# A state-space loop's sums without folds on GpSimd, two of eight products with C moved from VectorE to GpSimd, and bf16 matmuls in eight more turns of an attention

## The chip, the cores and the metric

The kernel runs on all eight cores of one Trainium2 chip, each with an eighth of the batch (8 of 64 sequences of 128 positions by 128 channels); no core talks to another. The metric is the device time in microseconds (us) of the slowest core. Five engines work at once on a core: PE (TensorE), DVE (VectorE), ACT (ScalarE), POOL (GpSimd) and SP, which issues the DMAs. Each runs its own list of instructions in order, and waits on semaphores.

## The reference, cut to what matters

A decoder of two layers: attention, cross-attention and experts; then state-space, cross-attention and experts. The change sits in the state-space part (twice per layer call, with two sets of norms) and in the cross-attention behind it.

```python
def step(h, ins):                                  # h: [batch, 256 channels, 16 states]
    d_t, B_t, C_t, u_t = ins
    dA = jnp.exp(d_t[:, :, None] * A)
    h = h * dA + (d_t * u_t)[:, :, None] * B_t[:, None, :]
    y = jnp.einsum('bds,bs->bd', h, C_t)
    return (h, y)
...
y = ys.transpose(1, 0, 2) + xm * D_ssm
y = y * jax.nn.silu(res)
return y @ out_w.T + out_b
...
out1 = mb(rmsnorm(x, norm1_w)); x1 = x + out1      # mb: the block with the steps above
out2 = mb(rmsnorm(x1, norm2_w)); out2 = memory_attend(out2, ...)
return x1 + out2
```

Behind it `L1_xattn_ref` is a plain cross-attention of 16 heads over 77 keys.

## The kernel before

`states` runs eight bodies: four groups of two sequences (N = 256 positions side by side) through the first block, then the same four through the second (V = 8). A body handles 256 channels in two halves h of 128 partitions and 16 states. Two states of one half are a unit u (CH = 2, a tile of 128 x 512), the two halves of the same two states are pair c, so a body has 16 units in 8 pairs. For a pair:

- ACT's `decays` makes exp(delta * A) into a PSUM bank, one of three (RING), so it may be three units ahead of the scans.
- POOL's `push` makes drive * B for both units in one instruction of 128 x 1024, up to four pairs ahead (PUSHES = 8 units).
- DVE's `scan` runs the recurrence of one unit into PSUM (`state_ps`), and `weigh` multiplies both units with the rows of C into `part` in SBUF (room for two pairs, PARTS = 4 units).
- POOL's `fold` adds the two states of the pair's first unit (128 x 256), three pairs behind its pushes (FOLD_BEHIND = 6 units).
- PE's `sum_states` adds the parts into `y_ps` by matmuls with the identity: one for the folded unit, two for the other. The sums of pair c - 1 stand in turn c of the body.

Between these stand other pieces, at fixed turns c. PE: `project_bc` of the next body at c = 1, `project_delta` of the next and `project_out` of the last body at c = 2, `turn_x` at 4, `project_u` at 5, `project_z` at 6 (for the body after next). ACT: two SiLUs at c = 0, `copy_bc` at the end of c = 2, `softplus_parts` and `softplus_log` at 3. DVE: `gate_y` of the last body at c = 0 (between the pair's product and the next scans), `add_out` and `log1p` (three operations on SBUF tiles) at 4. POOL: `deltas` of the next body at c = 7, behind its push and fold. Bodies 5 to 7 carry the memory read of the second block besides, bodies 6 and 7 also projections of the cross-attention as guests.

`cross_attention` then takes 32 turns n, each with four fp32 transposes of probabilities and 16 small matmuls with the values; turns 6 to 15 (all before the second group of four sequences) hold one wide bf16 matmul of 128 x 512 into the bank that the transposes overwrite (`keep_warm`, whose result nobody reads).

## Time and profile before

| | us |
|---|---|
| median of 3 runs | 682.34 (675.27 to 684.88) |
| the profiled execution | 680.01 |
| its slowest core, 1: span | 678.2, mean granted clock of TensorE 0.919 |
| the other cores' spans | 670.0 to 675.6 |
| the state-space loop on core 1 (first to last scan) | 242.1 to 519.4 |
| cross-attention behind it | 519 to 599 |

The profile shows one execution on the slowest core. Busy time counts an engine's own instructions; matmuls overlap, so PE's is an upper view. An fp32 matmul of the program stands as two records (passes). A timeline row of several instructions gives the time from the start of the first to the end of the last. A releaser is the instruction whose end set the semaphore that was waited for last.

### The profile page before, as it was taken

The numbers are of one execution on the slowest core, as the hardware profiler recorded it, in microseconds if no ns is written. First come the engines' busy times: TensorE is split into PE (matmuls) and PEld (weight loads), VectorE is DVE, ScalarE is ACT, GpSimd is POOL, SyncE is SP. The second block draws the span as 40 slices with busy tenths as digits, with TensorE's granted clock in tenths as the row PEclk, the third lists the DMA queues.
The fourth block names the chain that finished last, engine by engine and source line by source line (L and its number), as shares of the span: only waits on it lengthen the run. The fifth ranks groups of instructions, "written<-read, shape, count | busy, mean of one in ns | idle before, by whom it ended". The sixth has DMA issues, their size and how long they took to land. (4 is left out here: it accounts for less than half of the span.)

```text
span 678.2 us, 12060 instructions; the slowest of 8 cores (670.0 to 678.2 us)
## 1 busy us (share of the span) xinstructions
PE 542.2 (80%) x4017; PEld 353.3 (52%) x4017; DVE 544.6 (80%) x977; ACT 408.6 (60%) x985; POOL 388.9 (57%) x354
## 2 busy tenths in 40 slices
PE   3799987769798858776878676959687899979994
PEld 1355655326465545454655454746465656645563
DVE  2556887896675698999999999899999636987886
ACT  1566844136454775767676767666766576646562
POOL 3547145533233287878787999677995242224442
PEclk9789996779799979999889999789889887999998
DMA  6820001000000263973728170814300000000000
GB/s 157 254 58 2 2 3 32 1 0 1 2 1 1 69 182 91 267 205 125 172 97 202 50 218 34 205 43 144 106 1 0 3 1 1 3 2 1 1 17 16
DMA packets 20240, 47.02 MB, mean 69 GB/s; under 512 B 6579, under 2 KB 9476, under 8 KB 19410
## 3 DMA queue, kind: packets, MB, share of 16 engines
q1 hardware_dynamic: 20178, 46.25, 24.6%
q8 instruction: 32, 0.52, 0.3%
q14 instruction: 30, 0.25, 0.1%
HBM read 45.46 MB, written 0.79 MB: 68 GB/s over the span
## 5 line engine op out<-in xcount | busy, mean ns | idle before, releaser
L2851 POOL TENSOR_TENSOR ss_push<-ss_b_all,ss_drive 128x1024 f32<-128x1024 f32 x64 | 150.5, 2353 | 9.6 <-DVE ss_drive L2230 9.0
L2698 DVE TENSOR_TENSOR_SCAN ss_state_ps<-ss_decay_ps,ss_push 128x512 f32<-128x512 f32 x128 | 150.0, 1217 | 5.6
L2548 ACT ACTIVATE ss_decay_ps<-ss_delta,ss_neg_a 128x254 f32<-128x254 f32 x256 | 109.4, 468 | 47.9 <-DVE ss_state_ps L2698 43.5
L2709 DVE TENSOR_TENSOR ss_part<-ss_state_ps,ss_c_all 128x1024 f32<-128x1024 f32 x64 | 78.3, 1224 | 8.6 <-PE ss_y_ps L2335 6.6
L2331 PE MATMUL ss_y_ps<-ss_folded_part,w_first_ident 128*128 128x256 f32 x128 | 45.3, 438 | 36.3 <-POOL ss_folded_part L2863 36.2
L2335 PE MATMUL ss_y_ps<-ss_part,w_first_ident 128*128 128x256 f32 x256 | 70.1, 399 | 0.0
L2863 POOL TENSOR_TENSOR ss_folded_part<-ss_part 128x256 f32<-128x256 f32 x64 | 46.9, 732 | 27.1 <-DVE ss_part L2709 26.9
L2335 PEld LDWEIGHTS ss_y_ps<-ss_part,w_first_ident 128*128 128x128 f32 x256 | 51.8, 204 | 10.3 <-issue 2.3
L2063 POOL TENSOR_TENSOR em_hid_low<-em_hid,em_hid_high 128x512 f16<-128x512 f32 x24 | 27.8, 1161 | 50.2 <-ACT em_hid_high L1804 50.1
L2331 PEld LDWEIGHTS ss_y_ps<-ss_folded_part,w_first_ident 128*128 128x128 f32 x128 | 22.2, 206 | 51.4 <-POOL ss_folded_part L2863 48.3
L2063 POOL TENSOR_TENSOR gm_hid_low<-gm_hid,gm_hid_high 128x512 f16<-128x512 f32 x24 | 27.7, 1157 | 34.4 <-ACT gm_hid_high L1804 34.1
L539 ACT ACTIVATE ca_probs<-ca_scores,ca_neg_max 128x128 f32<-128x128 f32 x128 | 36.5, 388 | 14.1 <-DVE ca_neg_max L605 12.0
L1938 DVE SCALAR_TENSOR_TENSOR em_hid<-em_up_ps,w_moe_b_d_up_b,em_act_gate 128x512 f32<-128x512 f32 x32 | 23.7, 747 | 25.5 <-PE em_up_ps L1663 13.9
L1023 ACT ACTIVATE xa_probs<-xa_score,xa_neg_max 128x77 f32<-128x77 f32 x128 | 30.9, 336 | 15.8 <-DVE xa_neg_max L1068 11.2
L1796 ACT ACTIVATE em_act_gate<-em_gate_ps,w_moe_b_d_gate_b 128x512 f32<-128x512 f32 x32 | 21.9, 685 | 27.8 <-PE em_gate_ps L1663 27.5
L1796 ACT ACTIVATE gm_act_gate<-gm_gate_ps 128x512 f32<-128x512 f32 x32 | 19.1, 598 | 20.1 <-PE gm_gate_ps L1663 19.9
L1936 DVE TENSOR_TENSOR gm_hid<-gm_up_ps,gm_act_gate 128x512 f32<-128x512 f32 x32 | 21.9, 686 | 11.1 <-PE gm_up_ps L1663 10.6
L605 DVE TENSOR_REDUCE ca_neg_max<-ca_scores 128x4 f32<-128x512 f32 x32 | 21.8, 683 | 8.9 <-PE ca_scores L437 8.7
L1075 DVE COPY xa_probsT<-xa_pT 77x512 f32<-77x512 f32 x20 | 13.7, 685 | 18.7 <-PE xa_pT L931 18.7
L1804 ACT CAST gm_hid_high<-gm_hid 128x512 f16<-128x512 f32 x32 | 19.7, 614 | 11.3 <-DVE gm_hid L1936 11.2
L2287 PE MATMUL ss_side<-ss_xT,ss_w_tap 128*128 128x256 f32 x96 | 26.4, 411 | 0.0
L1804 ACT CAST em_hid_high<-em_hid 128x512 f16<-128x512 f32 x32 | 19.5, 611 | 7.4 <-DVE em_hid L1938 7.4
(441 smaller groups left out, 1535.5 us busy)
## 6 DMA issues: line engine op xcount, KB each, us to landing
ss_b_all<-bc_dram SPq DMA_DIRECT2D x32, 512.0 KB, 10.4
ss_c_all<-bc_dram SPq DMA_DIRECT2D x32, 512.0 KB, 11.5
w_moe_d_gate<-d_gate SPq DMA_DIRECT2D x1, 1024.0 KB, 10.5
w_moe_d_up<-d_up SPq DMA_DIRECT2D x1, 1024.0 KB, 13.1
...
```

The source lines that it names most:

```text
L539: last = nc.scalar.activation(probs[:, u % 2, hg, :], scores[:, n % SCORES, kn * hg:kn * hg + kn], ACT.Exp, bias=neg_max[:, n % SCORES, hg ...
L1023: last = nc.scalar.activation(probs[:, n % 2, hg, :], scores[n % SCORES][:, KV * hg:KV * hg + KV], ACT.Exp, bias=neg_max[:, n % SCORES, hg ...
L1796: nc.scalar.activation(act_gate[:, k % 2, :], gate_ps[:, k % 2, :], ACT.Silu, **bias).then_inc(activated, 1)
L1804: nc.scalar.copy(hid_high[:, k % SLOTS, :], hid[:, k % 4, :]).then_inc(hid_high_ok, 1)
L2063: nc.gpsimd.tensor_tensor(hid_low[:, k % SLOTS, :], hid[:, k % 4, :], hid_high[:, k % SLOTS, :], ALU.subtract).then_inc(hid_low_pool, 1)
L2331: last = nc.tensor.matmul(y_ps[:, h, 0:N], const["ident"][:], folded_part[:, (folds(g, u) - 1) % 2, :], start=False, stop=False)
L2335: last = nc.tensor.matmul(y_ps[:, h, 0:N], const["ident"][:], part[:, u % PARTS, i, :], start=False, stop=u == UNITS - 1 and i == CH - 1)
L2548: last = nc.scalar.activation(seq(decay_at(n)[:, i, :]), seq(delta[:, slot, h, :]), ACT.Exp, scale=neg_a[:, h, CH * c + i:CH * c + i + 1])
L2698: nc.vector.tensor_tensor_scan(flat(state_ps[:, n % SLOTS]), flat(decay_at(n)), flat(push_all[:, n % PUSHES]), 0.0, ALU.mult, ALU.add).the ...
L2709: nc.vector.tensor_tensor(part[:, first:first + 2], state_ps[:], rows, ALU.mult).then_inc(weighted, 1)
L2851: nc.gpsimd.tensor_tensor(push_all[:, first:first + 2], rows, drive[:, slot].unsqueeze(2).to_broadcast([128, 2, CH, N]), ALU.mult).then_in ...
L2863: nc.gpsimd.tensor_tensor(folded_part[:, k % 2, :], part[:, u % PARTS, 0, :], part[:, u % PARTS, 1, :], ALU.add).then_inc(part_folded, 1)
```

## The change

In `states` the folds go. Pairs 0 and 4 (POOL_PAIRS, the first and the fifth) are scanned into a new SBUF tile `pool_state`, one buffer for both; POOL multiplies it with C in place (`weigh` of POOL), in turn c + 3, behind that turn's push; PE adds all four states' products by four matmuls with the identity (`sum_pool_states`), two turns behind those of the other pairs, at the end of turns 3 and 7. The scans of such a pair wait until PE has summed the previous one (`pool_summed`). For the other six pairs DVE multiplies as before, and PE adds both units by two matmuls each. `open_sums` holds what starts a body's sums. In `cross_attention` the bf16 matmul stands in turns 6 to 23; the tile `v` is laid out without unused columns (its memsets write 1024 columns each, before 1280), which makes room; waits on `weighted` count 6 per body, and `pool_weighted` 2.

```diff
-            if 6 <= n < UNITS:
+            if 6 <= n < UNITS + 8:
                 keep_warm(nc, const, turn_bank(n)[:].rearrange("p (h t) -> p h t", h=HG), 1)
...
-    FOLDED, FOLD_BEHIND = tuple(range(0, UNITS, 2)), 6
+    POOL_PAIRS, SUM_BEHIND, POOL_BEHIND = (0, 4), 2, 3
+    SHARED = len(POOL_PAIRS)
+    OWN = PAIRS - SHARED
...
-    folded_part = sb("folded_part", [128, 2, N])
+    pool_state = sb("pool_state", [128, 2, CH, N])
...
+    own = lambda g, c: OWN * g + c - sum(1 for p in POOL_PAIRS if p < c)
+    shared = lambda g, c: SHARED * g + POOL_PAIRS.index(c)
+    part_of = lambda g, u: 2 * (own(g, u // 2) % (PARTS // 2)) + u % 2
...
         def sum_states(g, slot, u):
...
-            if u in FOLDED:
-                pe.wait_ge(part_folded, folds(g, u))
-                last = nc.tensor.matmul(y_ps[:, h, 0:N], const["ident"][:], folded_part[:, (folds(g, u) - 1) % 2, :], start=False, stop=False)
-            else:
-                pe.wait_ge(weighted, n // 2 + 1)
...
+            pe.wait_ge(weighted, own(g, u // 2) + 1)
+            for i in range(CH):
+                last = nc.tensor.matmul(y_ps[:, h, 0:N], const["ident"][:], part[:, part_of(g, u), i, :], start=False,
...
+        def sum_pool_states(g, c):
+
+            pe.wait_ge(pool_weighted, shared(g, c) + 1)
+            for h in range(2):
                 for i in range(CH):
...
+                    last = nc.tensor.matmul(y_ps[:, h, 0:N], const["ident"][:], pool_state[:, h, i, :], start=False, stop=False)
+            last.then_inc(pool_summed, 1)
...
+                        if c == 1 and u % 2 == 0:
+                            open_sums(g)
+                        if c - 1 not in POOL_PAIRS:
+                            sum_states(g, slot, u)
...
+                if c - 1 - SUM_BEHIND in POOL_PAIRS:
+                    sum_pool_states(g, c - 1 - SUM_BEHIND)
                 if more and c == 1:
                     project_bc(g + 1, 1 - slot)
...
-            after(dve, weighted, (n - SLOTS) // 2 + 1)
+            if u // 2 in POOL_PAIRS:
+                after(dve, pool_summed, shared(g, u // 2))
+                dst = pool_state[:, u % 2]
+            else:
+                after(dve, weighted, own(g, u // 2))
+                dst = state_ps[:, u % SLOTS]
...
-                weigh(g, c)
+                if c not in POOL_PAIRS:
+                    weigh(g, c)
...
+        def weigh(g, c):
+
+            pool.wait_ge(scanned, UNITS * g + 2 * c + 2)
+            pool.wait_ge(c_in[g % 2][c // (PAIRS // BC_PARTS)], 16 * (g // 2) + 16)
+            rows = c_rows(g % 2)[:, CH * c:CH * c + CH].unsqueeze(1).to_broadcast([128, 2, CH, N])
+            nc.gpsimd.tensor_tensor(pool_state[:], pool_state[:], rows, ALU.mult).then_inc(pool_weighted, 1)
+
+        def push_and_weigh(g, slot, c):
 
             push(g, slot, c)
-            behind = UNITS * g + 2 * c - FOLD_BEHIND
-            if behind >= 0:
-                fold(behind // UNITS, behind % UNITS)
+            if c - POOL_BEHIND in POOL_PAIRS:
+                weigh(g, c - POOL_BEHIND)
```

How the lists of instructions change, in a body without guests. The names after "waits" are those under which semaphores were first made; numbers are used again by later phases, so most of them tell nothing here. L2335 and L2337 are matmuls of `sum_states`, L2331 the one on a folded unit, L2346 those of `sum_pool_states`.

PE, turns 2 and 3, before: `project_delta`, `project_out`, then the sums of pair 2.

```order
L2316 MATMUL ss_side<-ss_rank,w_ssm_s_dt 128x256 [waits ca_resid,ss_rank_ok]
L2317 MATMUL ss_side<-ss_rank,w_ssm_s_dt 128x256
L2353 MATMUL ss_out_ps<-w_ssm_s_out_b,w_first_ones_row 128x128 [waits ca_first_free2,ca_first_q]
L2355 MATMUL ss_out_ps<-w_ssm_s_out,ss_y 128x128 x2
...
L2331 MATMUL ss_y_ps<-ss_folded_part,w_first_ident 128x256 [waits ss_part_folded]
L2335 MATMUL ss_y_ps<-ss_part,w_first_ident 128x256 [waits ca_high_k_ok]
L2335 MATMUL ss_y_ps<-ss_part,w_first_ident 128x256
```

PE, the same place now: the sums of pair 2, then those of pair 0.

```order
L2320 MATMUL ss_side<-ss_rank,w_ssm_s_dt 128x256 [waits ca_y_done,ss_rank_ok]
L2321 MATMUL ss_side<-ss_rank,w_ssm_s_dt 128x256
L2363 MATMUL ss_out_ps<-w_ssm_s_out_b,w_first_ones_row 128x128 [waits ca_first_free1,ca_first_free3]
L2365 MATMUL ss_out_ps<-w_ssm_s_out,ss_y 128x128 x2
...
L2337 MATMUL ss_y_ps<-ss_part,w_first_ident 128x256 [waits ca_first_k]
L2337 MATMUL ss_y_ps<-ss_part,w_first_ident 128x256
L2337 MATMUL ss_y_ps<-ss_part,w_first_ident 128x256 [waits ca_first_k]
L2337 MATMUL ss_y_ps<-ss_part,w_first_ident 128x256
L2346 MATMUL ss_y_ps<-ss_pool_state,w_first_ident 128x256 [waits ss_pool_weighted]
L2346 MATMUL ss_y_ps<-ss_pool_state,w_first_ident 128x256 x3
```

Pair 2 has four matmuls where it had three, and four more of pair 0 stand behind them, ahead of all that turn 4 holds.

DVE, pairs 3 and 4, before: the products with C (L2709) behind each pair's scans, then `add_out` and the three operations of `log1p`.

```order
L2709 TENSOR_TENSOR ss_part<-ss_state_ps,ss_c_all 128x1024 [waits ca_first_k,ca_low_ok]
L2698 SCALAR_TENSOR_TENSOR ss_state_ps<-ss_decay_ps,ss_push 128x512 [waits ca_high_k_ok,ca_high_ok,ca_split_ok] x2
L2709 TENSOR_TENSOR ss_part<-ss_state_ps,ss_c_all 128x1024 [waits ca_first_k,ca_maxed,ca_low_ok]
L2726 TENSOR_TENSOR ss_x<-ss_out_ps,r_x 128x256 [waits ca_first_free3]
L2684 SCALAR_TENSOR_TENSOR ss_conv<-ss_conv,ss_drive 128x512 [waits ca_var_ok]
L2686 SCALAR_TENSOR_TENSOR ss_conv<-ss_drive,ss_conv 128x512 [waits ca_aggr]
L2689 SCALAR_TENSOR_TENSOR ss_drive<-ss_log,ss_conv 128x512 [waits ca_rstd_ok,ca_aggr]
```

DVE, the same place now.

```order
L2729 TENSOR_TENSOR ss_part<-ss_state_ps,ss_c_all 128x1024 [waits ca_first_q,ca_high_k_ok]
L2718 SCALAR_TENSOR_TENSOR ss_pool_state<-ss_decay_ps,ss_push 128x512 [waits ss_pool_summed,ca_low_ok,ca_high_ok] x2
L2746 TENSOR_TENSOR ss_x<-ss_out_ps,r_x 128x256 [waits ca_first_free2]
L2699 SCALAR_TENSOR_TENSOR ss_conv<-ss_conv,ss_drive 128x512 [waits ca_aggr]
L2701 SCALAR_TENSOR_TENSOR ss_conv<-ss_drive,ss_conv 128x512 [waits ca_parts]
L2704 SCALAR_TENSOR_TENSOR ss_drive<-ss_log,ss_conv 128x512 [waits ca_var_ok,ca_parts]
```

Pair 4's product is gone from DVE, and its scans wait for `pool_summed`.

POOL, turn 7, before: the body's last push, a fold, and `deltas`.

```order
L2851 TENSOR_TENSOR ss_push<-ss_b_all,ss_drive 128x1024 [waits ca_low_ok,ca_stat]
L2863 TENSOR_TENSOR ss_folded_part<-ss_part 128x256 [waits ca_first_k,ca_high_k_ok]
L2228 TENSOR_TENSOR ss_delta<-ss_drive,ss_delta 128x512 [waits ss_relu_ok,ca_out_ok]
L2230 TENSOR_TENSOR ss_drive<-ss_delta,ss_u_in 128x512 [waits ca_parts]
L2851 TENSOR_TENSOR ss_push<-ss_b_all,ss_drive 128x1024 [waits ca_low_ok,ca_stat,ca_normed]
```

POOL, the same place now.

```order
L2872 TENSOR_TENSOR ss_push<-ss_b_all,ss_drive 128x1024 [waits ca_high_k_ok,ca_resid]
L2880 TENSOR_TENSOR ss_pool_state<-ss_pool_state,ss_c_all 128x1024 [waits ca_q_bias_ok,ca_high_k_ok]
L2231 TENSOR_TENSOR ss_delta<-ss_drive,ss_delta 128x512 [waits ss_relu_ok,ca_rstd_ok]
L2233 TENSOR_TENSOR ss_drive<-ss_delta,ss_u_in 128x512 [waits ca_stat]
L2872 TENSOR_TENSOR ss_push<-ss_b_all,ss_drive 128x1024 [waits ca_high_k_ok,ca_resid,ca_scale_ok]
```

The product of pair 4 stands where a fold stood, behind the same push and ahead of `deltas`.

## Rows read from the trace of the kernel before

**Rows 1.** The page: busy time of each engine, its share, instructions.
```profile
PE 542.2 (80%) x4017; PEld 353.3 (52%) x4017; DVE 544.6 (80%) x977; ACT 408.6 (60%) x985; POOL 388.9 (57%) x354
```

**Rows 2.** Stretches: PE, PEld, DVE, ACT, POOL busy, clock, DMA share, GB/s.
```profile
343.30:376.10 32.80, 25.64 (x105) 17.96 (x104) 31.67 (x29) 24.03 (x57) 27.51 (x21) 0.95 0.51 128
376.10:409.70 33.60, 24.50 (x105) 16.74 (x104) 32.43 (x31) 23.97 (x57) 31.36 (x30) 1.00 0.43 129
568.00:586.00 18.00, 18.00 (x303) 12.64 (x301) 15.75 (x39) 14.05 (x52) 6.92 (x7) 1.00 0.01 4
```

**Rows 3.** Waits of DVE, 282 to 523: us in total, times, longest.
```profile
DVE ss_part L2709 <- PE ss_y_ps L2335: 3.8, 3, 3.0
```

**Rows 4.** Groups by line, 282 to 523: busy us, mean ns | idle before.
```profile
L2698 DVE TENSOR_TENSOR_SCAN ss_state_ps<-ss_decay_ps,ss_push 128x512 f32<-128x512 f32 x110 | 128.8, 1216 | 4.5
L2709 DVE TENSOR_TENSOR ss_part<-ss_state_ps,ss_c_all 128x1024 f32<-128x1024 f32 x56 | 68.5, 1224 | 5.7 <-PE ss_y_ps L2335 3.8
L2684 DVE SCALAR_TENSOR_TENSOR ss_conv<-ss_conv,ss_drive 128x512 f32<-128x512 f32 x6 | 6.9, 1148 | 0.0
L2863 POOL TENSOR_TENSOR ss_folded_part<-ss_part 128x256 f32<-128x256 f32 x56 | 41.1, 734 | 25.8 <-DVE ss_part L2709 25.5
```

**Rows 5.** DVE's timeline in body 4, pairs 2 to 4 and `log1p`: start, us.
```profile
385.37 2.35 DVE L2698 TENSOR_TENSOR_SCAN ss_state_ps<-ss_decay_ps,ss_push 128x512 f32<-128x512 f32 x2
387.76 1.22 DVE L2709 TENSOR_TENSOR ss_part<-ss_state_ps,ss_c_all 128x1024 f32<-128x1024 f32 x1
389.11 2.35 DVE L2698 TENSOR_TENSOR_SCAN ss_state_ps<-ss_decay_ps,ss_push 128x512 f32<-128x512 f32 x2
...
392.85 2.35 DVE L2698 TENSOR_TENSOR_SCAN ss_state_ps<-ss_decay_ps,ss_push 128x512 f32<-128x512 f32 x2
395.23 1.22 DVE L2709 TENSOR_TENSOR ss_part<-ss_state_ps,ss_c_all 128x1024 f32<-128x1024 f32 x1
396.37 0.41 DVE L2726 TENSOR_TENSOR ss_x<-ss_out_ps,r_x 128x256 f32<-128x256 f32 x1
396.70 1.37 DVE L2684 SCALAR_TENSOR_TENSOR ss_conv<-ss_conv,ss_drive 128x512 f32<-128x512 f32 x1
398.10 1.09 DVE L2686 SCALAR_TENSOR_TENSOR ss_conv<-ss_drive,ss_conv 128x512 f32<-128x512 f32 x1
```

**Rows 6.** ACT's timeline in the same body: a unit's decays, then `copy_bc`.
```profile
387.82 0.87 ACT L2548 ACTIVATE ss_decay_ps<-ss_delta,ss_neg_a 128x254 f32<-128x254 f32 x2 [0.24 <-DVE ss_state_ps L2698]
...
388.89 0.35 ACT L2512 COPY ss_rank<-ss_side 64x256 f32<-64x256 f32 x1
```

**Rows 7.** PE's timeline in the same body, turns 2 to 4.
```profile
389.30 0.70 PE L2316 MATMUL ss_side<-ss_rank,w_ssm_s_dt 64*128 64x256 f32 x2 [1.22 <-ACT ss_rank L2512]
...
390.36 0.48 PE L2353 MATMUL ss_out_ps<-w_ssm_s_out_b,w_first_ones_row 1*128 1x128 f32 x2
...
392.37 0.60 PE L2331 MATMUL ss_y_ps<-ss_folded_part,w_first_ident 128*128 128x256 f32 x2
392.81 1.03 PE L2335 MATMUL ss_y_ps<-ss_part,w_first_ident 128*128 128x256 f32 x4
```

**Rows 8.** POOL's timeline in the same body, turn 7.
```profile
395.15 2.37 POOL L2851 TENSOR_TENSOR ss_push<-ss_b_all,ss_drive 128x1024 f32<-128x1024 f32 x1
397.48 1.17 POOL L2863 TENSOR_TENSOR ss_folded_part<-ss_part 128x256 f32<-128x256 f32 x1
```

**Rows 9.** All instructions of L2684: duration in ns, min/median/max; first, last start.
```profile
L2684 DVE SCALAR_TENSOR_TENSOR ss_conv<-ss_conv,ss_drive x8: 692/1102/1366, 235.5 to 470.7; 128x512 f32<-128x512 f32 x8
```

**Rows 10.** DVE and POOL in body 7: a small operation beside a push.
```profile
484.70 2.35 POOL L2851 TENSOR_TENSOR ss_push<-ss_b_all,ss_drive 128x1024 f32<-128x1024 f32 x1
...
485.85 1.22 DVE L193 TENSOR_TENSOR ss_halves<-ss_stats 128x2 f32<-128x2 f32 x1
```

**Rows 11.** PE in cross-attention: a wide bf16 matmul, then the transposes.
```profile
548.60 0.38 PE L205 MATMUL xa_pT<-r_causal,r_ident 128*128 128x512 bf16 x1
548.82 0.60 PE L931 MATMUL xa_pT<-w_first_ident,xa_probs 128*77 128x128 f32 x4
```

More of the change, by code:

```diff
@@ L777, in cross_attention @@
     normed_x, weighted, scanned = (end.sems[n] for n in ("normed", "weighted", "scanned"))
[L778 removed]
+    gated, remembered, activated, pool_weighted = (end.sems[n] for n in ("gated", "remembered", "activated", "pool_weighted"))
     def sb(name, shape, dtype=F32):
@@ L1187, in gpsimd @@
         tail, _ = yield lead
-        add_parts(("q", 0, 1))
-        tail(-4)
-        add_parts(("q", 0, 2))
-        tail(-3)
-        add_parts(("q", 0, 3))
-        tail(-2)
+        for hg in range(1, HG):
+            add_parts(("q", 0, hg))
         tail(0)
@@ L2216, in source @@
         return (later["x1"] if v >= NG else x), G * (v % NG)
-    folds = lambda g, u: len(FOLDED) * g + sum(1 for f in FOLDED if f <= u)
+    own = lambda g, c: OWN * g + c - sum(1 for p in POOL_PAIRS if p < c)
+    shared = lambda g, c: SHARED * g + POOL_PAIRS.index(c)
+    part_of = lambda g, u: 2 * (own(g, u // 2) % (PARTS // 2)) + u % 2
+    sums = lambda g, u: 2 * own(g, u // 2) + u % 2 + 1
     def decay_at(n):
@@ L2498, in silus @@
             nc.scalar.activation(gate[:, g % GATES], gate[:, g % GATES], ACT.Silu).then_inc(gates_ok, 1)
-            after(act, summed, UNITS * (g - 2) + 2 if g >= 2 else 0)
+            after(act, summed, sums(g - 2, 1) if g >= 2 else 0)
             after(act, drive_ok, g - 1)
@@ L2703, in weigh @@
             dve.wait_ge(scanned, n + 2)
-            if c % (PAIRS // BC_PARTS) == 0:
+            if c % (PAIRS // BC_PARTS) == 0 or c - 1 in POOL_PAIRS:
                 dve.wait_ge(c_in[g % 2][c // (PAIRS // BC_PARTS)], 16 * (g // 2) + 16)
-            after(dve, summed, n + 2 - PARTS)
-            first = n % PARTS
+            after(dve, summed, 2 * own(g, c) + 2 - PARTS)
+            first = part_of(g, 2 * c)
             rows = c_rows(g % 2)[:, CH * c:CH * c + CH].unsqueeze(1).to_broadcast([128, 2, CH, N])
@@ L2711, in gate_y @@
         def gate_y(g, slot):
-            dve.wait_ge(summed, UNITS * g + UNITS)
+            dve.wait_ge(summed, sums(g, UNITS - 1))
             dve.wait_ge(gates_ok, g + 1)
```

63 lines of the change are left out of this document (25 added, 38 removed).

## The prediction

> **What bounds the kernel now.** I read the page's busy times first: PE and DVE are both busy for 80% of the span [rows 1], which says nothing of a stage. The stretches do: in two bodies of the state-space loop (each from the end of one body's last scan to the next one's) DVE is busy 31.67 of 32.80 us and 32.43 of 33.60, POOL 27.5 to 31.4, PE 24.5 to 25.6 and ACT 24 [rows 2]. So DVE sets the loop's pace. The waits say the same: over seven bodies DVE lost 3.8 us to PE's sums, in three places, one of them 3.0 us [rows 3]. Nearly all of DVE's time is scans (1.22 us) and products with C (1.22 us) [rows 4], and a pair comes every 3.74 us (389.11 to 392.85) [rows 5]. In the cross-attention's second half it is PE that never rests: 18.00 of 18.00 us at the full 2.4 GHz [rows 2].
>
> **The change, part by part.**
>
> *Two products leave DVE.* Without the product a pair costs DVE its scans, 2.35 to 2.38 of the 3.74 us [rows 5]: 1.36 less, 2.7 per body. Scanning into SBUF instead of PSUM is not in the trace; I take the same 1.17 us a scan, and allow 0.1 either way, 3 us over 32 scans.
>
> *POOL's load.* The product on POOL has the form of a push, 128 x 1024 out of two SBUF operands, 2.35 to 2.37 us [rows 8]; four folds of 0.73 [rows 4] would give 2.9 as the upper bound. I take the push. Two of these, 4.7 us, replace eight folds, 5.9 us, and POOL no longer waits 25.8 us for products [rows 4]. POOL doesn't become the bound.
>
> *PE's load.* Eight matmuls more per body. A matmul is two passes; the two of the fold take 392.37 to 392.81, so 0.22 each [rows 7], 0.44 a matmul and 3.5 us a body. PE has some 7 us free [rows 2]. What counts is where they stand.
>
> *A new wait at pair 4.* Its scans need the one `pool_state`, which is free once PE has summed pair 0. PE does that at the end of turn 3, behind `project_delta`, `project_out` and pair 2's sums. Follow body 4. The scans of pair 2 end at 387.72 [rows 5]; ACT's next decays wait for this, then it copies rank, to 389.24 [rows 6]; `project_delta` starts at 389.30, `project_out` at 390.36, and pair 2's sums at 392.37 [rows 7]. All of this hangs on the scans' end and stays. Then pair 2 needs eight passes (before six) and pair 0 eight: 16 x 0.22 = 3.5, to 395.9, and 0.1 for the signal. DVE would be at pair 4's scans at 392.85 [rows 5]. It waits 3.2 us, more than the two products give. Behind DVE's wait stand pair 4's scans and everything else of the body. The bounds: 0, if PE reached pair 2 earlier than these rows show, to 6.5 more where PE's clock is low.
>
> *A new collision at `log1p`.* POOL's product for pair 4 starts when that pair's scans end, as its push of turn 7 (free to start when pair 3 is scanned, 3.9 us ahead) is over by then. DVE goes on to `add_out` (0.33 us from start to start) and then to operations on two SBUF tiles. Such an operation doesn't run beside POOL: L2684 began at 396.70, POOL's push ended at 397.52, and L2684 took 1.37 us [rows 5, 8], where its shortest takes 0.69 [rows 9]; the fold behind it took 1.17 instead of 0.73 [rows 4, 8]; an operation on two elements took 1.22 us and ended just as a push did [rows 10]. So L2684 waits 2.35 - 0.33 = 2.0 us for the product. Today it pays 1.15 - 0.69 = 0.46 on average [rows 4]. Added: 1.5 us, in the seven bodies with a `log1p`. Bounds: 0, if both run side by side, to 2.0.
>
> The Trainium skill speaks against the change here: SBUF — State Buffer, section Who interferes with whom, says that a VectorE instruction with two SBUF inputs and a GpSimd instruction that reads SBUF exclude each other, whoever comes second waiting for the whole of the first. The trace agrees, with the 1.37 us above. By that rule the sum is the one below, and without it the seven bodies would give back 10.5 us.
>
> *At the body's start* the third unit's decays stand behind ACT's SiLUs, and DVE comes 1.4 us sooner: 0.2 us a body, an estimate.
>
> Body by body: bodies 1 to 4 change by -2.7 + 3.2 + 1.5 + 0.2 = +2.2, together +8.8. Body 0 has no `project_out` (2.0 us less in front of the sums, 390.36 to 392.37 [rows 7]): 0. Bodies 5 and 6 have a further four passes in `project_out`: +3.1 each, 6.2. Body 7 has no `log1p` and no `project_delta`, but guests on PE: +0.8. Sum +15.8. Core 1, the slowest, had a wait of 3.0 us for PE in one of these bodies [rows 3], which the new one covers: +12.8 there; the others get the full sum, and come to the same 691.
>
> *Eight wide bf16 matmuls.* From one such matmul to the transposes behind it are 0.22 us [rows 11]. PE is full there [rows 2], so 8 x 0.22 = +1.7. Nothing to regain: the clock of that stretch is 1.00 [rows 2]. Bounds 0 (all of it in waits) to 3.5 (at 1.2 GHz).
>
> *At nothing:* SP's waits for both counters (they concern the body before last), `v`'s layout (same elements, shorter memsets, POOL has room), ACT's changed waits (reached a body ago). If POOL had no room, the memsets' time would count.
>
> Sum on the profiled execution: 680.0 + 12.8 + 1.7 = 694.5. The median of the runs is 2.3 above that execution, which gives 696.8. I say 696.
>
> **The rivals.**
>
> *Only the collision.* PE gets to pair 0's sums in time. For it: PE has 7 us free. Against it: the chain from 387.72 to 392.37 is ACT's and PE's own. Then 8 x -2.7 + 7 x 1.5 + 1.7 = -9.4: 673.
>
> *Only the wait.* POOL's product and `log1p` run side by side, or `log1p` gets in first. Then 10.5 less: 685.5.
>
> *DVE remains the bound, with neither.* The other side: 8 x -2.7 + 1.7 = -19.9: 662, faster. It decides if the sums of pair 0 are done 5.1 us after pair 2's scans (387.72 to 392.85), for which PE would have to start them by 391.1; it starts them at 394.1.
>
> *The low clock falls on the new chain.* PE is now waited for, in turns 2 and 3 and again in turn 7, where pair 4's sums end 0.2 us before the next body needs the buffer. The mean clock of a body is 0.95 to 1.00 [rows 2]. One stretch at 1.2 GHz doubles PE's 6.5 us between rank and scan: +6.5 each. Two of them: 709; one: 702. Against it: PE has less idle time in the new order.
>
> **How the numbers follow.** Both waits, as summed: 0.45, 690 to 702. Only the wait: 0.17. Only the collision: 0.10. Neither: 0.08. Low clock: 0.20. The forecast is the first. The range 673 to 707 leaves out "neither" and part of the low clock's, some 0.15. A measurement of this kernel tells some 2% from no change: below 668.7 or above 696.0. Slower: half of the first and the low clock, 0.43. Faster: "neither", 0.07. The same: 0.50.
>
> **What would show it.** Bodies without guests should take 35 us, not 33. DVE should wait some 3 us for PE (L2346) ahead of pair 4's scans in six or seven bodies; L2699, the first of `log1p`, should take 2.5 us or more with POOL's L2880 beside it; L2880 should take 2.35. The second half of the cross-attention should be 1.7 us longer. A body of 30 us would mean that neither wait came; one of 32, that one did. The forecast is wrong if DVE's waits for `pool_summed` are short, or if L2699 stays near 1.1 us.

## The result, and the profile after

The changed kernel took 708.46 us (median of 4 runs, 706.61 to 714.33), the kernel before in the same runs 680.89 (675.27 to 684.88): 1.0426 times as long, with an interval of 1.0354 to 1.0498. It is slower by 4.3%, and above the top of the range (707). The longest of the four, 714.33, had one die at a lower clock (0.885, where the other cores had some 0.92); the interval goes by the three others, 706.61 to 709.88. The profiled execution took 706.61.

The spans of the cores are 698.8 to 704.8, and the page is of core 2. Its busy times first, which answer to [rows 1]:

```profile
span 704.8 us, 12214 instructions; the slowest of 8 cores (698.8 to 704.8 us)
...
PE 578.5 (82%) x4153; PEld 384.7 (55%) x4153; DVE 539.2 (77%) x961; ACT 410.2 (58%) x985; POOL 380.8 (54%) x306
```

DVE has lost work (544.6 to 539.2) and share, PE has gained 36 us of busy time. Of these, 136 more records of 0.22 would explain 30; more passes at the low clock can be the rest. The stretches show where it lies. Two bodies from scan end to scan end, then turns 6 to 15 and 17 to 24 of the cross-attention (PE, PEld, DVE, ACT, POOL busy, then granted clock, DMA share, GB/s), in the kernel after:

```profile
351.03:386.53 35.50, 27.38 (x121) 19.95 (x120) 30.96 (x28) 24.22 (x56) 26.72 (x16) 1.00 0.42 120
386.53:425.30 38.77, 32.23 (x121) 23.39 (x120) 30.97 (x28) 24.28 (x56) 29.56 (x25) 0.87 0.39 110
564.63:590.31 25.68, 22.48 (x267) 14.14 (x271) 15.27 (x34) 18.68 (x57) 11.27 (x12) 0.93 0.01 2
592.34:605.86 13.52, 13.52 (x218) 9.35 (x214) 10.44 (x25) 10.50 (x39) 3.47 (x3) 1.00 0.01 3
```

and the same two stretches of the cross-attention in the kernel before, core 1 (they begin where ScalarE starts a turn's exponentials, one turn ahead of PE: what is called turns 17 to 24 here holds PE's turns 16 to 23, in which the eight new matmuls stand):

```profile
533.58:565.64 32.06, 28.73 (x263) 17.57 (x267) 15.36 (x34) 18.89 (x58) 12.29 (x12) 0.72 0.01 1
568.47:580.59 12.12, 12.12 (x211) 8.52 (x206) 10.25 (x24) 10.28 (x40) 3.46 (x3) 1.00 0.01 3
```

Three things are to be seen. A body at the full clock takes 35.50, not 32.85 [rows 2], and DVE idles in 4.5 us of it. A body whose mean clock is 0.87 takes 3.3 more, with the same instructions and the same DVE time. In the cross-attention the eight wide matmuls cost 1.4 us, and the stretch ahead of them was 6.4 shorter, because the low clock that lay on it (mean 0.72) now lies elsewhere (0.93).

DVE's waits on core 2 from 277 to 520, body 1 to the start of body 7 (us in total, times, longest), to compare with [rows 3]:

```profile
DVE ss_pool_state L2718 <- PE ss_y_ps L2346: 38.0, 11, 9.3
DVE ss_state_ps L2718 <- ACT ss_decay_ps L2563: 0.6, 4, 0.2
```

The ledger of the bodies, from scan end to scan end (body 0 from the loop's first scan), in us:

| body | 0 | 1 | 2 | 3 | 4 | 5 | 6 | 7 | sum |
|---|---|---|---|---|---|---|---|---|---|
| before, core 1 | 35.1 | 32.9 | 33.2 | 32.9 | 33.5 | 35.9 | 37.7 | 36.2 | 277.3 |
| after, core 2 | 34.7 | 37.2 | 37.2 | 35.5 | 38.8 | 41.5 | 45.4 | 38.4 | 308.5 |

The loop is 31.2 longer where the forecast had 12.8; the cross-attention from turn 6 to the start of turn 31 is 5.9 shorter (56.5 to 50.6) where it had +1.7; what is behind it is 1.5 longer, and the loop starts 0.2 earlier. Together 26.6, the difference of the spans (678.2 to 704.8). Over all eight cores the loop grew from 274.1 to 306.1 on the mean.

Now one body of each kind. DVE in body 3, at the full clock, from pair 3's scans on:

```profile
362.96 2.35 DVE L2718 TENSOR_TENSOR_SCAN ss_state_ps<-ss_decay_ps,ss_push 128x512 f32<-128x512 f32 x2
365.34 1.22 DVE L2729 TENSOR_TENSOR ss_part<-ss_state_ps,ss_c_all 128x1024 f32<-128x1024 f32 x1
369.97 2.34 DVE L2718 TENSOR_TENSOR_SCAN ss_pool_state<-ss_decay_ps,ss_push 128x512 f32<-128x512 f32 x2 [3.41 <-PE ss_y_ps L2346]
372.22 0.40 DVE L2746 TENSOR_TENSOR ss_x<-ss_out_ps,r_x 128x256 f32<-128x256 f32 x1
372.54 2.74 DVE L2699 SCALAR_TENSOR_TENSOR ss_conv<-ss_conv,ss_drive 128x512 f32<-128x512 f32 x1
375.31 0.69 DVE L2701 SCALAR_TENSOR_TENSOR ss_conv<-ss_drive,ss_conv 128x512 f32<-128x512 f32 x1
```

Both new costs are in these rows: 3.41 us of waiting for PE, and 2.74 for an operation of 0.69. From 282 to 523 the latter is (busy us, mean ns | idle before):

```profile
L2699 DVE SCALAR_TENSOR_TENSOR ss_conv<-ss_conv,ss_drive 128x512 f32<-128x512 f32 x6 | 16.4, 2742 | 0.0
```

DVE and PE in body 4, where the wait at the same place is 6.67:

```profile
408.74 2.34 DVE L2718 TENSOR_TENSOR_SCAN ss_pool_state<-ss_decay_ps,ss_push 128x512 f32<-128x512 f32 x2 [6.67 <-PE ss_y_ps L2346]
```
```profile
398.65 0.70 PE L2320 MATMUL ss_side<-ss_rank,w_ssm_s_dt 64*128 64x256 f32 x2 [2.00 <-ACT ss_rank L2527]
...
400.12 0.71 PE L2365 MATMUL ss_out_ps<-w_ssm_s_out,ss_y 128*128 128x128 f32 x4
...
401.48 1.22 PE L2365 MATMUL ss_out_ps<-w_ssm_s_out,ss_y 128*128 128x128 f32 x4
402.50 3.62 PE L2337 MATMUL ss_y_ps<-ss_part,w_first_ident 128*128 128x256 f32 x8
405.91 2.69 PE L2346 MATMUL ss_y_ps<-ss_pool_state,w_first_ident 128*128 128x256 f32 x8
```

The four passes of L2365 take 0.71 and then, 1.4 us later, 1.22; pair 2's sums take 3.62 where body 3 has 1.89. PE had been idle for 2.00 us ahead of this chain, and 1.22 in the body that [rows 7] show.

Bodies 5 and 6 in the same kernel on core 1, where the clock was full in body 5:

```profile
427.12:463.80 36.68, 30.28 (x141) 22.64 (x140) 31.21 (x29) 25.19 (x59) 28.66 (x18) 1.00 0.40 116
463.80:509.17 45.37, 34.86 (x130) 24.34 (x129) 37.07 (x40) 24.82 (x53) 27.20 (x18) 0.77 0.30 94
```

**The low clock on the chain, over all cores.** The chain is what PE does from `project_delta` to the sums that DVE waits for. In the kernel before the low clock already fell on it, in 16 of the 40 bodies 1 to 5 of the eight cores, and it cost little: these bodies took 33.1 to 34.0, the others 32.8 to 33.5. Only in body 5 of core 1, with 35.9, did it cost more, and this is the wait of 3.0 in [rows 3]. The sums take 1.91 there for 1.03 in [rows 7]:

```profile
429.62 1.91 PE L2335 MATMUL ss_y_ps<-ss_part,w_first_ident 128*128 128x256 f32 x4
```
```profile
431.67 1.23 DVE L2709 TENSOR_TENSOR ss_part<-ss_state_ps,ss_c_all 128x1024 f32<-128x1024 f32 x1 [2.96 <-PE ss_y_ps L2335]
```

With the change the low clock is on the chain in 27 of the 40, and in 7 of the 8 bodies 6 (0 of 8 before). Bodies 1 to 4 take 35.5 without it and 37.2 to 40.3 with it: DVE now waits for the end of the chain even at the full clock, so what the chain loses, DVE loses too.

### The profile page after: what moved, and what is told of

Same layout as the page of the kernel before. It is cut to its first block and busy times, and to the rows that moved or that the text cites. A ratio compares the mean times of both kernels' runs of the same rounds, so it can differ in the third digit from the quotient of the medians.

```text
span 704.8 us, 12214 instructions; the slowest of 8 cores (698.8 to 704.8 us)
## 1 busy us (share of the span) xinstructions
PE 578.5 (82%) x4153; PEld 384.7 (55%) x4153; DVE 539.2 (77%) x961; ACT 410.2 (58%) x985; POOL 380.8 (54%) x306
## 5 line engine op out<-in xcount | busy, mean ns | idle before, releaser
L2718 DVE TENSOR_TENSOR_SCAN ss_state_ps<-ss_decay_ps,ss_push 128x512 f32<-128x512 f32 x96 | 113.1, 1217 | 5.7 <-ACT ss_decay_ps L2563 1.7
L2337 PE MATMUL ss_y_ps<-ss_part,w_first_ident 128*128 128x256 f32 x384 | 105.7, 419 | 12.2 <-DVE ss_part L2729 11.9
L2337 PEld LDWEIGHTS ss_y_ps<-ss_part,w_first_ident 128*128 128x128 f32 x384 | 76.8, 209 | 37.2 <-DVE ss_part L2729 22.8
L2718 DVE TENSOR_TENSOR_SCAN ss_pool_state<-ss_decay_ps,ss_push 128x512 f32<-128x512 f32 x32 | 37.4, 1209 | 43.2 <-PE ss_y_ps L2346 43.2
L2880 POOL TENSOR_TENSOR ss_pool_state<-ss_pool_state,ss_c_all 128x1024 f32<-128x1024 f32 x16 | 38.0, 2376 | 56.4 <-DVE ss_pool_state L2718 56.4
L2729 DVE TENSOR_TENSOR ss_part<-ss_state_ps,ss_c_all 128x1024 f32<-128x1024 f32 x48 | 58.8, 1224 | 1.7
L2061 POOL TENSOR_TENSOR gm_hid_low<-gm_hid,gm_hid_high 128x512 f16<-128x512 f32 x24 | 27.7, 1157 | 35.9 <-ACT gm_hid_high L1802 35.6
L1025 ACT ACTIVATE xa_probs<-xa_score,xa_neg_max 128x77 f32<-128x77 f32 x128 | 30.9, 336 | 12.2 <-DVE xa_neg_max L1070 11.6
L2346 PE MATMUL ss_y_ps<-ss_pool_state,w_first_ident 128*128 128x256 f32 x128 | 31.5, 390 | 0.0
L2291 PE MATMUL ss_side<-ss_xT,ss_w_tap 128*128 128x256 f32 x96 | 30.9, 467 | 0.0
L2346 PEld LDWEIGHTS ss_y_ps<-ss_pool_state,w_first_ident 128*128 128x128 f32 x128 | 25.6, 200 | 4.0
```

Of the source, the lines that this page charges most:

```text
L1025: last = nc.scalar.activation(probs[:, n % 2, hg, :], scores[n % SCORES][:, KV * hg:KV * hg + KV], ACT.Exp, bias=neg_max[:, n % SCORES, hg ...
L2061: nc.gpsimd.tensor_tensor(hid_low[:, k % SLOTS, :], hid[:, k % 4, :], hid_high[:, k % SLOTS, :], ALU.subtract).then_inc(hid_low_pool, 1)
L2291: last = nc.tensor.matmul(dst, w_tap[:, i, cols], xT[:, :, i:i + T], start=False, stop=i == TAPS - 1)
L2337: last = nc.tensor.matmul(y_ps[:, h, 0:N], const["ident"][:], part[:, part_of(g, u), i, :], start=False, stop=u == UNITS - 1 and i == CH - 1)
L2346: last = nc.tensor.matmul(y_ps[:, h, 0:N], const["ident"][:], pool_state[:, h, i, :], start=False, stop=False)
L2718: nc.vector.tensor_tensor_scan(flat(dst), flat(decay_at(n)), flat(push_all[:, n % PUSHES]), 0.0, ALU.mult, ALU.add).then_inc(scanned, 1)
```

## The experiments

**Each new wait by itself.** In the first kernel PE sums pair 0 in turn 2, ahead of `project_delta`, where it otherwise waits for rank. In the second, GpSimd's product of pair 4 stands behind `deltas`, so that `log1p` has gone by.

```diff
 # sums_first
-                if c - 1 - SUM_BEHIND in POOL_PAIRS:
-                    sum_pool_states(g, c - 1 - SUM_BEHIND)
+                if c in (2, 7):
+                    sum_pool_states(g, {2: 0, 7: 4}[c])
```
```diff
 # weigh_late, GpSimd
             push(g, slot, c)
-            if c - POOL_BEHIND in POOL_PAIRS:
-                weigh(g, c - POOL_BEHIND)
+            if c == POOL_BEHIND:
+                weigh(g, 0)
...
                     if c == 7:
                         deltas(pool, nc.gpsimd, g + 1, 1 - slot)
+                if c == 7:
+                    weigh(g, 4)
```

> The changed kernel with one edit: PE adds the products of pair 0 in turn 2 ahead of project_delta, in the time in which it waits for rank (2.0 us), instead of at the end of turn 3. The buffer stays single. Theory (the place of these sums behind the chain over rank and project_out is the cause): DVE's wait for them falls from 3.3 to 9.7 us a body to under 0.5 us, the time comes to 666 to 675 us, and the low-clock stretch in turns 2 and 3 no longer costs DVE anything. Rival (one buffer for two pairs is too little wherever the sums stand): above 690 us.

> The changed kernel with one edit: POOL's product of pair 4 stands behind deltas in turn 7, and so after log1p. Theory (the first operation of log1p is held up by that product for its 2.05 us over 0.69): it takes 0.7 to 1.2 us again, seven bodies give back 1.5 to 2.0 us each, 11 to 14 us in all: 694 to 698 us. Rival (the collision is hidden behind other waits): 705 to 710 us with a short L2699.

| kernel | median (runs) | against before |
|---|---|---|
| pair 0's sums first | 680.97 (10) | 1.0038, 1.0004 to 1.0072 |
| product of pair 4 late | 701.29 (4) | 1.0347, 1.0283 to 1.0412 |

With the sums first the wait is gone and bodies 2 and 3 take 32.0 us. PE in body 2 of that kernel:

```profile
317.77 1.89 PE L2346 MATMUL ss_y_ps<-ss_pool_state,w_first_ident 128*128 128x256 f32 x8
319.94 0.70 PE L2320 MATMUL ss_side<-ss_rank,w_ssm_s_dt 64*128 64x256 f32 x2 [0.28 <-ACT ss_rank L2527]
```

The eight passes lie in time that PE idled away, and the chain behind them starts as early as it did. With this one move the kernel is 27 us shorter. So one buffer for two pairs is enough where the sums stand early, and the collision is still there: L2699 took 2.47 in body 2. The total missed my 675, for two reasons that the records show: body 6 took 40.5 (below), and on five of the eight cores the low clock now fell on turns 17 to 24 of the cross-attention, which took 18.6 us there and 13.52 on the other three.

With the product late the collision is gone: L2699 took 0.68 to 0.88 (min, median, max in ns):

```profile
L2699 DVE SCALAR_TENSOR_TENSOR ss_conv<-ss_conv,ss_drive x8: 681/682/877, 234.4 to 489.3; 128x512 f32<-128x512 f32 x8
```

against, in the changed kernel,

```profile
L2699 DVE SCALAR_TENSOR_TENSOR ss_conv<-ss_conv,ss_drive x8: 693/2741/2745, 235.4 to 497.9; 128x512 f32<-128x512 f32 x8
```

That is 2.06 less in each body. Some of it comes back at the next body's start, where the scans of pair 0 wait 0.66 for pair 4's sums (0.17 in the changed kernel). Bodies 1 to 4 are 1.9 to 2.0 shorter than those of the changed kernel with as much low clock (35.2 for 37.2, 36.9 for 38.8). The total gave 7 us where I had expected 11 to 14, and 701.29 is above my 694 to 698: the low clock was on the chain in 34 of the 40 bodies 1 to 5, and body 6 took 47.2 on six cores (45.4 on six cores before this edit). The wait is left: 43.6 us in all on core 0.

```profile
DVE ss_pool_state L2718 <- PE ss_y_ps L2346: 43.6, 12, 9.3
```

**Is it the clock, and what brings it there?** The changed kernel, with eight wide bf16 matmuls on PE in the place where it waits for rank:

```diff
                 if more and c == 2:
+                    if out >= 0:
+                        ...
+                        keep_warm(nc, const, out_ps[:].rearrange("p h (b t) -> p (h b) t", t=T), 8)
                     project_delta(g + 1)
```

> The changed kernel with one edit: eight wide bf16 matmuls into the free out_ps bank ahead of project_delta, where PE sits idle 2.0 us for rank. They add nothing to what is computed and read by nobody. Theory (PE's idle time ahead of the chain lets its clock fall to 1.2 GHz in turns 2 and 3, which turns DVE's wait from 3.3 us into 5 to 9.7): the waits of the bodies come to 3 to 4.5 us each, and the time falls by 10 to 18 us to 690 to 698 us. Rival (the clock falls for another reason than this idle time): 706 to 714 us, since the extra matmuls lengthen PE's part.

Measured: 701.44 (700.99 and up, 4 runs), 1.0345 of before (1.0281 to 1.0409). In the profiled execution bodies 2 to 4 on core 0 all took 35.52, and PE's chain ran through at full speed:

```profile
360.10 1.89 PE L205 MATMUL ss_out_ps<-r_causal,r_ident 128*128 128x512 bf16 x8
362.27 0.70 PE L2320 MATMUL ss_side<-ss_rank,w_ssm_s_dt 64*128 64x256 f32 x2 [0.28 <-ACT ss_rank L2532]
...
364.80 0.71 PE L2365 MATMUL ss_out_ps<-w_ssm_s_out,ss_y 128*128 128x128 f32 x4
365.35 1.89 PE L2337 MATMUL ss_y_ps<-ss_part,w_first_ident 128*128 128x256 f32 x8
367.08 1.89 PE L2346 MATMUL ss_y_ps<-ss_pool_state,w_first_ident 128*128 128x256 f32 x8
```

So work in the gap keeps the low clock off what follows: over all cores it was on the chain in 5 of the 40 bodies 1 to 5, each time in body 1. It isn't gone from the body: in bodies 3 and 4 the mean clock is 0.95, and the low stretch lies behind the chain, where DVE doesn't wait for PE. The matmuls cost nothing, since they end 0.28 before rank is there. Body 1 (37.2) and body 6 (47.75) stayed long on this core, and the total missed the 698 that I had allowed by 3. The wait at the full clock remains: 3.4 us in bodies 2 to 4.

**Is it the tile that two pairs share?** A kernel with a second `pool_state` gave no time: with the larger tile another one (`xa_scales`, of the cross-attention) lay where `x1` was still being read. Instead only pair 0 goes to GpSimd, with PE's order as the change has it:

```diff
-    POOL_PAIRS, SUM_BEHIND, POOL_BEHIND = (0, 4), 2, 3
+    POOL_PAIRS, SUM_BEHIND, POOL_BEHIND = (0,), 2, 3
...
-    BODIES, PAIRS, OWN, SHARED = 8, 8, 6, 2
+    BODIES, PAIRS, OWN, SHARED = 8, 8, 7, 1
```

> The changed kernel, but only the first pair's product goes to GpSimd; the fifth stays on VectorE. Then no scan within a body waits for the sums of a product of the same body, so if the wait in turn 4 comes from the one tile that the two pairs share, it is gone with PE's order left as the change has it, and so is the collision of the pair-4 product with the log terms. Bodies of before without folds took 32.4 us; less one product of 1.22 that is 31.2. Time: 681 - 5 x 1.6 = 673 (range 667 to 679), wait for the sums of the shared tile under 1 us in the whole loop. Rival: what slows the change is PE's eight passes behind project_out, whoever uses the tile, and VectorE then waits in turn 4 or 5 for the sums of its own parts: 34 us a body, over 690.

Measured: 690.24 (684.27 to 691.59, 4 runs), 1.018 (1.011 to 1.0251). The rival was right in the place of the wait and in the bodies; its total of over 690 came by luck (in the profiled execution, 691.59, the time is that of core 3, 689.8, whose turns 6 to 15 took 32.1 us and not 25.8; the other seven cores are at 679.5 to 683.8, with the same bodies of 34.4). DVE and PE in body 3 of this kernel:

```profile
358.48 2.35 DVE L2718 TENSOR_TENSOR_SCAN ss_state_ps<-ss_decay_ps,ss_push 128x512 f32<-128x512 f32 x2
363.19 1.23 DVE L2729 TENSOR_TENSOR ss_part<-ss_state_ps,ss_c_all 128x1024 f32<-128x1024 f32 x1 [2.37 <-PE ss_y_ps L2337]
```
```profile
354.92 0.70 PE L2320 MATMUL ss_side<-ss_rank,w_ssm_s_dt 64*128 64x256 f32 x2 [2.00 <-ACT ss_rank L2527]
...
358.42 1.22 PE L2365 MATMUL ss_out_ps<-w_ssm_s_out,ss_y 128*128 128x128 f32 x4
359.43 3.62 PE L2337 MATMUL ss_y_ps<-ss_part,w_first_ident 128*128 128x256 f32 x8
```

The scans of pair 4 now pass, and its product waits instead, for the room in `part` that pair 2 holds. Here the wait is all clock: at the full clock `project_out` and pair 2's sums would take 2.0 and 1.9 us as in body 3 above, not 3.4 and 3.6, and be done before DVE comes. The 2.00 us of idle time are the same as in the changed kernel, and the low clock was on the chain in 40 of 40 bodies 1 to 5. So the clock's part of the wait needs no shared tile; taking pair 0's passes out of turn 1 made the gap. The part at the full clock, 3.41, is gone here, and with the sums first too: it needs both, the shared tile and the sums behind the chain.

**Both cures together.** `first_late` has both edits of above. `combo` has the wide matmuls of turns 16 to 23 taken out as well (`n < UNITS` again); the expectations of `combo` and `before_warm` call them turns 24 to 31, which is a slip.

> The changed kernel with both cures at once: the passes of pair 0's sums in turn 2 ahead of the projections (the first cure alone gave 32.0 us for a body without a guest's delay), and GpSimd's product of pair 4 behind the deltas (which alone took the pair-5 step of a body from 6.7 to 4.6 us, and put 0.45 us on the next body's first scans). If the two costs are separate, a body is 32.0 - 2.06 + 0.45 = 30.4 us; five such bodies and the first save 5 x 1.6 + 2.0 = 10 us against the first cure alone: 681 - 10 = 671 (range 665 to 676). Rival: with the collision gone the low clock comes to lie on some other chain of PE (project_out, norm), and the bodies stay near 32: 678 to 682.

> As the run with both cures, and the wide bf16 products again only up to the end of the first attention group (no pass in turns 24 to 31). Turns 17 to 24 of the attention took 12.09 us before and 13.52 after where PE's clock was full: 1.4 us less than the kernel with both cures, if the clock stays as it is. Rival: without the wide products the low clock falls on turns 17 to 31 and it is 2 to 6 us longer than the kernel with both cures.

| kernel | median | against before |
|---|---|---|
| both cures | 677.27 (670.69 to 683.95, 10 runs) | 0.9944, 0.9903 to 0.9985 |
| both, no wide matmuls in turns 16 to 23 | 689.42 (683.05 to 728.36, 4 runs) | 1.0138, 1.0023 to 1.0253 |

With both cures bodies 2 and 3 take 30.2 and 30.6 us, 2.6 and 2.3 less than 32.85, where two products less should give 2.7. DVE in the turn where both costs were (body 2, core 2):

```profile
322.74 2.33 DVE L2718 TENSOR_TENSOR_SCAN ss_pool_state<-ss_decay_ps,ss_push 128x512 f32<-128x512 f32 x2
324.99 0.40 DVE L2746 TENSOR_TENSOR ss_x<-ss_out_ps,r_x 128x256 f32<-128x256 f32 x1
325.58 0.69 DVE L2699 SCALAR_TENSOR_TENSOR ss_conv<-ss_conv,ss_drive 128x512 f32<-128x512 f32 x1 [0.19 <-ACT ss_conv L2554]
```

Bodies 1, 4 and 5 took 31.7 to 31.9. I put this down to low clock on `project_out` when I wrote what I expected of `norm_fed`, and that is wrong: in body 1 the mean granted clock is 1.00, and bodies 2 and 3, the short ones, have low clock in them (0.94). The rows show three other costs, the last of them not printed here: in body 1 the scans of pair 0 wait 2.02 for pair 4's sums of body 0, in body 4 L2699 lies beside a push, and in body 5 `add_out` waits 1.5 for ScalarE.

```profile
275.42:307.22 31.80, 28.47 (x128) 21.58 (x127) 28.80 (x27) 25.24 (x60) 25.61 (x15) 1.00 0.64 186
307.22:337.45 30.23, 27.94 (x118) 20.95 (x117) 28.90 (x27) 23.89 (x56) 26.54 (x15) 0.94 0.59 171
```
```profile
278.69 2.34 DVE L2718 TENSOR_TENSOR_SCAN ss_pool_state<-ss_decay_ps,ss_push 128x512 f32<-128x512 f32 x2 [2.02 <-PE ss_y_ps L2346]
...
386.70 1.99 DVE L2699 SCALAR_TENSOR_TENSOR ss_conv<-ss_conv,ss_drive 128x512 f32<-128x512 f32 x1 [0.19 <-ACT ss_conv L2554]
```

The total is 6 above the 671 that I expected, in the profiled execution through the cross-attention: on four cores turns 17 to 24 took 18.6 us with low clock, and 13.52 on the other four, whose spans are 665.0 to 668.5. Four of the ten executions took 670.7 to 672.9.

`combo` missed by much, and its rival understated it. On core 1 the low clock began at 549.2 and stayed for 41 us, from turn 14 to turn 28. The two rows are turns 17 to 30, the first of core 1, the second of core 2, where the clock stayed up:

```profile
558.88:593.97 35.09, 35.09 (x365) 23.42 (x357) 20.21 (x48) 18.14 (x67) 6.92 (x7) 0.55 0.01 2
```
```profile
551.27:572.90 21.63, 21.40 (x361) 14.92 (x353) 19.59 (x48) 17.35 (x66) 6.93 (x7) 1.00 0.01 3
```

One core of eight is enough for the metric. PE is fully busy in both. In none of the profiled executions with the wide matmuls up to turn 23 was the clock low in turns 25 to 30; where it was low in turns 17 to 24 (four cores with both cures, five with the sums first), it was low for 20.5 us and then up. This speaks for the wide matmuls bringing it up again, but a single core's stretch in `combo` and two in `no_folds` below are all that stands on the other side, and on the 21 other cores without them (8 of the kernel before, 7 and 6 of these two) the clock was full in turns 17 to 30 as well.

**The two other parts alone**, each put into the kernel before: no folds, with all eight products still on DVE (`FOLDED = ()`), and the wide matmuls up to turn 23.

> The kernel before with no folds at all and all eight products still on VectorE: eight passes of 0.22 us more for PE in each body (1.8 us), eight folds of 1.17 us less for GpSimd (9.4 us). In the trace of before VectorE waits neither for sums nor for folds in the pairs, so the bodies stay at 32.9 and the time within 1% of before (674 to 684), if PE's eight passes lie beside VectorE's work. Rival: the passes alone, without the products on GpSimd, already put PE behind or let its clock fall on the chain, and the kernel is 2% or more slower (from 691).

> The kernel before with one wide bf16 product more in each of the turns 24 to 31, and nothing else changed: eight passes of about 0.2 us. Turns 17 to 24 took 12.09 us before and 13.52 with the change, so +1.4 us there and the same loop: 679 to 683 against 678 to 681 for the kernel before. Rival: the products hold the clock up in the tail behind, and the time is the same or less.

The wide matmuls alone: 680.11 (677.33 and up, 11 runs), 1.0013 (0.9977 to 1.0049). Turns 17 to 24 took 13.52 on every core, 12.1 before, and turns 25 to 30 9.37 for 9.54: 1.2 us in all, with the loop as before (on the mean of the cores 273.9 us, and 274.1 without them).

No folds: bodies 1 to 4 took 32.4 to 32.8 on seven cores, no longer than before, so eight more passes on PE, where PE has room, cost nothing. Low clock was on the chain in none of the 40 bodies 1 to 5, and PE idled at most 0.42 ahead of it. What I had not looked for: the loop took 268.1 to 269.1 us, 5 to 6 less than the 274.1 of the kernel before and the same as with both cures (268.2 to 269.1). So dropping the folds by itself gives all that the loop gains there, and the two products moved to GpSimd give nothing on top as they stand: what they save in bodies 2 and 3 (30.2 and 30.6 for 32.4 to 32.8) is lost in body 0 (33.0 to 33.9 for 31.5 to 31.7) and body 6 (42.9 for 36.2 to 37.5).

The whole loop, without folds (core 4) and with both cures (core 2): with both cures DVE is busy 11 us less and idle 11 us more.

```profile
241.26:509.88 268.62, 230.53 (x988) 168.36 (x986) 256.69 (x255) 197.41 (x449) 191.82 (x127) 0.96 0.46 133
```
```profile
241.81:510.85 269.04, 233.53 (x974) 171.66 (x974) 245.66 (x239) 195.77 (x449) 226.63 (x143) 0.92 0.46 133
```

The total is inconclusive: 671.73 in one execution and 689 to 692 in four, in which one or two cores had long low clock in the cross-attention (in the profiled one cores 1 and 2, turns 17 to 24 in 21.2 us, all of it low) while the others' spans were 665 to 668.

**Body 6.** Most of what is left of the loss sits here. The normalizing of the second block (L2771) stands in turn 1, and in the changed kernel took 4.06 us for two instructions, 1.00 before (L2751). The same row in each:

```profile
476.35 4.06 DVE L2771 TENSOR_SCALAR r_x<-ss_acc,ss_mv,ss_rstd 128x128 f32<-128x128 f32 x2
```
```profile
458.44 1.00 DVE L2751 TENSOR_SCALAR r_x<-ss_acc,ss_mv,ss_rstd 128x128 f32<-128x128 f32 x2
```

GpSimd makes two pushes beside it, from 475.68 to 480.34. Three kernels on top of both cures: normalizing in turn 2 (`norm_later`); that with the eight matmuls of `fed_clock` (`norm_fed`); turn 2 in body 6 alone (`norm_split`).

```diff
-                if out >= NG + 1 and c == 1:
+                if out >= NG + 1 and c == 2:                      # norm_later, norm_fed
+                if out >= NG + 1 and c == (2 if more else 1):     # norm_split
                     norm(out - 1)
```

> Both cures, and VectorE's two normalizing operations a turn later (turn 2 in place of 1), where GpSimd's push stands. In body 6 of the run with both cures they took 4.06 us for two, GpSimd working beside them, then ScalarE's rank copy and PE's projections came late, and VectorE waited 2.45 us for project_out and 2.39 for the bias; the body took 42.9 us. Expected: body 6 at 39 to 41, body 7 the same 36.1: 677 - 3 = 674 (670 to 677). Rival: GpSimd's pushes stand there as well, so the operations are held as long, and the body stays at 42 to 43.

> The kernel before this one in the list, with eight wide bf16 products of PE ahead of project_delta, while PE waits for ScalarE's rank copy. With both cures bodies 1, 4 and 5 took 31.8 us where the clock fell to 1.2 GHz on project_out, and 30.2 to 30.6 in bodies 2 and 3 where it fell elsewhere. If idle time of PE in front of that chain is what brings the low clock there, bodies 1 to 5 all take 30.2 to 30.6: 3 x 1.5 = 4 us less than the kernel before this one. Rival: the eight products put the chain back by 1 us or more a body and the bodies become 31 to 32: the same or slower.

> Both cures, and VectorE's normalizing operations in turn 2 in body 6 alone, in turn 1 in body 7. With them in turn 2 of both bodies, body 6 took 37.4 us in place of 42.9, and body 7 45.2 in place of 36.1, because there PE's transposes of x for the attention (L888) waited 4.0 us for the normalized rows and the sums stood behind them. So body 6 at 37.4 and body 7 at 36 to 37: 674.7 - 8.5 = 666 (662 to 671), 1.7% faster than the kernel before, the first version that is plainly faster than it. Rival: the end of body 6 earlier moves the low clock onto turns 17 to 31 of the attention, where it cost 5 us in the run with both cures: 671 to 675.

| kernel | median | against before | body 6 | body 7 |
|---|---|---|---|---|
| both cures | 677.27 | 0.9944, 0.9903 to 0.9985 | 42.9 | 36.2 |
| norm_later | 674.68 (10 runs) | 0.9950, 0.9914 to 0.9985 | 37.5 | 45.2 |
| norm_fed | 678.30 (10 runs) | 1.0012, 0.9983 to 1.0041 | 38.5 | 45.3 |
| norm_split | 677.30 (12 runs) | 0.9977, 0.9932 to 1.0022 | 37.5 | 39.8 |

Body 6 gained 5.4, more than expected. In body 7 PE's transposes for the cross-attention waited for the normalized rows, and the sums stood behind them:

```profile
490.60 1.08 PE L888 MATMUL xa_side<-w_first_ident,r_x 128*128 128x128 f32 x4 [4.03 <-DVE r_x L2771]
```

`norm_split` brought most of that back (loop 267.4 on core 1, 272.8 with `norm_later`) and gained nothing in the total that can be told from `norm_later` (six of its twelve executions took 672.6 to 673.6): on five cores turns 6 to 15 now held 18 us of low clock and took 32.1, where `norm_later` had 6.8 and 27.9. My rival had named the right stretch of the kernel and the wrong turns. In `norm_fed` the low clock vanished from bodies 1 to 5 on every core, and none of them got shorter: bodies 1, 4 and 5 took 32.5, 31.9 and 32.4 (all eight cores within 0.3), which bears out that the clock was not what made them longer than 2 and 3. Bodies 2 and 3 took 30.9 and not 30.2 to 30.6, as L2699 waited 0.9 for ScalarE, behind the later `project_delta`; there a gap of 0.28 was all there was to fill.

## Why the prediction was wrong

- *DVE is the pace of the loop, and two products less are 2.7 us a body*: right where nothing else stands in the way, 2.6 and 2.3 in bodies 2 and 3 with both cures.
- *POOL has room, at 2.35 a product*: right, 2.38 on the mean.
- *The wait at pair 4, 3.2 us at the full clock*: right in place and size, 3.41 in body 3.
- *The collision at `log1p`, +1.5 to 2.5 or more*: right in kind. L2699 took 2.74. Six of them took 16.4 us in the stretch in which they took 6.9 before [rows 4], 1.6 more each.
- *A body of 35 us*: 35.5 at the full clock.
- **The step that failed**: the sum puts low clock on PE's new chain at nothing, and the rival that names it got 0.20, with "Against it: PE has less idle time in the new order". On core 2 the clock was low on the chain in five of the six bodies that carry both projections (1, 2, 4, 5 and 6). Against bodies at the full clock (35.5 for bodies 1 to 4; 36.7 for body 5 on core 1; for body 6, 42.2 on core 3, where the chain kept the full clock) it cost 1.7, 1.7, 3.3, 4.8 and 3.2 us, 14.7 together. The loop came out 18.4 above the forecast.
- *Why that step failed.* I had counted idle time over the body. By that count there was as much as before (8.1 us of 35.5, against 7.2 and 9.1 in [rows 2]), since DVE's wait stretches the body. What mattered was, first, the place. The change takes the six passes of pair 0 from ahead of the wait for rank and puts eight behind it. Before, PE stood idle for 1.2 to 1.3 us ahead of the chain in 22 of the 40 bodies 1 to 5, and the low clock was on the chain in 16 of these; in the other 18 PE came late and without a gap, as the low clock had fallen on its work ahead of the chain, and it was low on none of these chains. Now the gap is 2.00 in all 40, and the low clock is there in 27. So it is having a gap, more than its growth from 1.22 to 2.00, that goes with the low clock; with both cures, at a gap of 0.28, it was still there in 12 of 40. Second, what it costs: before, the chain had time to spare, now DVE waits for its end. I had the row with 1.22 [rows 7], the diff, and the wait of 3.0 in [rows 3], which was this very thing. I read that wait as one that the new one would cover, took 3.0 off, and body 5 of core 1 to core 2 rose by 5.6 where the sum had 0.1.
- The rival's price was sound for a part of the chain: up to +3.3 in bodies 1 to 4 of core 2, where I had 6.5 for all of it. That its "two of them: 709" is close to the 708.46 measured is luck: five bodies paid, each less.
- *The terms of bodies 5 and 6, +3.1 each*: at the full clock they were +3.8 (32.9 to 36.7) and, on core 3, +4.5 (37.7 to 42.2); with the low clock +5.6 and +7.7. In body 6 it is not only the clock: the normalizing, which the forecast didn't cost, is held twice by GpSimd, and rank, `project_out` and the sums come later for it.
- *The wide matmuls, +1.7*: 1.4 there and 0.2 back, 1.2.
- **Not in the sum**: the cross-attention's low clock. Its turns 6 to 15 ran from 25.7 to 32.1 us in the kernels of this study, with the same instructions, by where low clock fell. It gave the changed kernel 6.4 on this core; without that the profiled execution would have been at 713, an estimate from the two rows above.

The Trainium skill, in TensorE: Matmul & The Clock Gate, section HAM oscillation — how this bites in real kernels, tells of a loop in which a wait ahead of each tile, of some 3 to 5 us, lowered the clock anew for each tile. The bodies here are like it in kind, with a shorter wait: 2.00 us of idle time ahead of the low clock in body 4. A body with the same gap (3, 35.50 us) kept the full clock, so the gap makes it likely and doesn't settle it.
